# A Macaron block: the loop over chunks written out, another order of the engines' work, q/k/v in f32

### What is the reference?

```python
h = jax.nn.relu(jnp.einsum('bsh,hi->bsi', hidden_states, W1) + b1)
return jnp.einsum('bsi,ih->bsh', h, W2) + b2
...
qp = jax.nn.elu(jnp.einsum('bhcsd,hdf->bhcsf', q, proj)) + 1.0
kp = jax.nn.elu(jnp.einsum('bhcsd,hdf->bhcsf', k, proj)) + 1.0
kv = jnp.einsum('bhcsf,bhcsd->bhcfd', kp, v)
num = jnp.einsum('bhcsf,bhcfd->bhcsd', qp, kv)
z = 1.0 / (jnp.einsum('bhcsf,bhcf->bhcs', qp, ksum) + 1e-08)
...
x = x + 0.5 * _L0_ffn_ref(_layernorm(x, axis=-1), L0_ffn_W1, L0_ffn_b1, L0_ffn_W2, L0_ffn_b2)
x = x + _L0_attn_ref(_layernorm(x, axis=-1), L0_attn_w_qkv, L0_attn_w_out, L0_attn_b_out, L0_attn_proj)
x = x + 0.5 * _L0_ffn_ref(_layernorm(x, axis=-1), L0_ffn_W1, L0_ffn_b1, L0_ffn_W2, L0_ffn_b2)
```

### What was edited?

The loop is gone: all four chunks are written out, and what an engine does is a row of 32 slots, one for each head n of all chunks, with the same three duties in each (features of head n + 2, scores of head n, mix of head n - 1) and a `fill(c, s)` for slot s of chunk c that holds a piece of other work. In chunk c's eight slots stand FFN-A of chunk c + 2, LN and q/k/v of chunk c + 1, attention's end and LN and up products of FFN-B of chunk c - 1, and the down products of FFN-B of chunk c - 2. The prologue does FFN-A of chunks 0 and 1, and q/k/v of chunk 0. After the last slot come the down products of chunk 2, and chunk 3's end whole, without halves.

- `qk_packed`, `v_blocks` have two homes each, by c % 2; `x_b2`, `x1_bout`, `x2_b2` hold all tiles, x3 two chunks.
- S and O share one bank (SO); three banks G (GA, GB, GC) serve all the rest. Scores are copied one head at a time.
- q, k, v: `xnT1` stays in f32, with `wqk` and `wv_out` in f32. A q or k product is one 512-column f32 matmul, v four of 128 columns. ACT casts both q and k.
- v: ACT copies it once (`v_rows`); POOL multiplies it with a mask of the own block (`spread_v`, one TENSOR_TENSOR of 128x2176) into `v_blocks`.
- The six loads of `proj` go from ACT's queue to SP's; the constant rows of `qk_packed` are filled by DMA (`move_ones`) from a small tile instead of by memsets; x is loaded in four pieces.

```diff
-            def qk_product(tokens=slice(0, CHUNK)):
-
-                for g in range(2):
-                    mm = split_product(wide[0][:, g, tokens], wqk_hi[:, g, :], wqk_lo[:, g, :], 1, tokens)
...
+            def qk_product(c, g, bank):
+
+                wait(pe, xn_hi[1], c + 1)
+                pe.matmul(bank[:, tokens(c)], wqk[:, g, :], xnT1[:, tokens(c)], start=True, stop=True).then_inc(qk_sum, 1)
...
+            for n in range(HEADS * NC):
+                c, h = divmod(n, HEADS)
+                divided = h % HALF == 1
+                if not divided:
+                    if n:
+                        mix(n - 1)
+                    score(n)
+                if n + 2 < HEADS * NC:
+                    if n + 2 == HEADS:
+                        pe.wait_ge(ones_moved, 32)
+                    wait(pe, feat_ready, n + 1)
+                    feature_product(n + 2)
+                if divided:
+                    fill_before(c, h)
+                    mix(n - 1)
+                    score(n)
+                fill(c, h)
+            mix(HEADS * NC - 1)
+            pe.wait_ge(hidden_ready[1], NI * (NC - 2) + 2)
+            for i in range(NI):
+                ffn_down(1, NC - 2, i, GA)
+            turn_attn(NC - 1, GC)
+            out_product(NC - 1, SO)
+            turn_normed(2, NC - 1, GB)
...
+                if s == 0 and mid:
+                    norm_apply(1, c + 1, x1)
+                if s == 0 and new:
+                    normed_lo(0, c + 2, GB)
+                if s == 1 and older:
+                    ffn_b_residual(c - 2, GA)
+                if s == 2 and old:
+                    attn_residual(c - 1, GC)
+                if s == 3 and mid:
+                    qk_lo_part(c + 1, 0, GB)
+                    qk_lo_part(c + 1, 1, GC)
+                if s == 4 and old:
+                    norm_apply(2, c - 1, x2)
+                if s == 5 and c + 3 < NC:
+                    wait(dve, x_loaded[c + 3], 16)
+                    norm_stats(0, c + 3, x_in[:, rows(c + 3), :])
+                if s == 6 and old:
+                    normed_lo(2, c - 1, GA)
+                if s == 6 and new:
+                    ffn_a_residual(c + 2, GB)
+                if s == 7 and c + 3 < NC:
+                    norm_apply(0, c + 3, x_in[:, rows(c + 3), :])
...
+            for c in range(NC):
+                if c >= 1:
+                    reciprocal_root(2, c - 1)
+                    add_b2(c - 1)
+                if c + 1 < NC:
+                    spread_v(c + 1)
```

More of the change, by code:

```diff
@@ L318, in score @@
-            def score(c, h):
-                wait(pe, feat_ready, HEADS * c + h + 1)
-                if h and h % GROUP == 0:
-                    wait(pe, scores_out, NG * c + h // GROUP)
-                for t in range(NT):
+                    krows = slice(s * KROWS, (s + 1) * KROWS)
+                    mm = pe.matmul(wide[n % 2][:, s, tokens(c)], proj_packed[krows, h, :],
+                                   qk_packed[krows, c % 2, h, tokens(c)], start=True, stop=True)
+                mm.then_inc(feat_sum, 1)
@@ L552, in v_copy, with normed_hi @@
[L552 to L559 removed]
+            def normed_hi(k, c, bank):
+                wait(act, turned[k], c + 1)
+                nc.scalar.copy(xnT_hi[k][:, tokens(c)], bank[:, tokens(c)]).then_inc(xn_hi[k], 1)
@@ new lines, in _ @@
+            for i, bank in enumerate((W0A, W0B, GC, GA)):
+                relu(0, 1, i, bank)
+            normed_copy(0, GB)
+            qk_hi_copy(0, 0, W1A)
+            qk_hi_copy(0, 1, W1B)
+            act.wait_ge(rows_set, 2)
+            v_copy(0, SO)
+            act.wait_ge(minus_one_set, 1)
+            exp(0)
+            exp(1)
+            for n in range(HEADS * NC):
+                c, h = divmod(n, HEADS)
+                if h % HALF != 1:
+                    scores_copy(n)
+                if n + 2 < HEADS * NC:
+                    exp(n + 2)
+                if h % HALF == 1:
+                    scores_copy(n)
+                fill(c, h)
@@ L678, in norm_apply @@
-            def norm_apply(k, src, tiles=slice(0, NT)):
-                for t in range(tiles.start, tiles.stop):
-                    nc.vector.tensor_scalar(xn[k][:, t, :], src[:, t - tiles.start, :], mean[k][:, t:t + 1],
+                nc.vector.scalar_tensor_tensor(out=var_eps[k][:, 0:n], in0=gap_sq[k][:, 0:n], scalar=0.25,
+                                               in1=spread[k][:, 0:n], op0=ALU.mult, op1=ALU.add).then_inc(stat_part[k], 1)
+            def norm_apply(k, c, src):
+                wait(dve, rstd_ready[k], c + 1)
+                wait(dve, turned[k], c)
+                for t in range(TILES[c]):
+                    nc.vector.tensor_scalar(xn[k][:, t, :], src[:, t, :], mean[k][:, t:t + 1],
@@ new lines, in _ @@
+            ffn_a_residual(1, GB)
+            feature(0)
+            feature(1)
+            for n in range(HEADS * NC):
+                c, h = divmod(n, HEADS)
+                if h == 0 and c:
+                    divide(c - 1, 1)
+                if h == HALF:
+                    divide(c, 0)
+                if n + 2 < HEADS * NC:
+                    feature(n + 2)
+                fill(c, h)
+            divide(NC - 1, 1)
+            ffn_b_residual(NC - 2, GA)
+            attn_residual(NC - 1, SO)
```

1101 lines of the change are left out of this document (495 added, 606 removed).

### Where does the old version spend its time?

One profiled execution on the slowest core, in us unless ns is written; L12 is line 12 of the kernel. 1 busy time (PEld: TensorE's weight loads), 2 busy tenths in 40 slices (PEclk: granted clock), 3 DMA queues, 4 the chain that ended last, 5 costly groups with the idle time before them and its releaser, 6 DMA issues.

```text
span 176.8 us, 4637 instructions
## 1 busy us (share of the span) xinstructions
PE 135.2 (76%) x1899; PEld 103.4 (58%) x1899; DVE 113.8 (64%) x271; ACT 85.4 (48%) x132; POOL 33.8 (19%) x39
## 2 busy tenths in 40 slices
PE   0059758499965869799979879997887889948593
PEld 0049747266844567358746758774575646737493
DVE  6489669984569434954497569639855945652611
ACT  0417213487481218455665294857438429721160
POOL 5660179200002000700020025002000610000320
PEclk9999995559995675558999999999999969996999
DMA  5840003240000180000000710000062010000011
GB/s 169 244 122 0 2 0 122 82 155 0 4 4 0 52 310 0 0 0 4 4 2 4 304 55 30 29 0 0 0 247 109 0 59 4 4 4 0 0 59 59
DMA packets 10054, 9.91 MB, mean 56 GB/s; under 512 B 692, under 2 KB 6840, under 8 KB 10040
## 3 DMA queue, kind: packets, MB, share of 16 engines
q1 hardware_dynamic: 9168, 9.31, 15.1%
q10 hardware_dynamic: 872, 0.40, 0.8%
HBM read 2.36 MB, written 1.05 MB: 19 GB/s over the span
## 4 chain that ended last, share of the span: by engine, by line
PE 50%; DVE 29%; issue 8%; ACT 7%; ACTq 2%; POOL 1%; DVEq 0%; POOLq 0%
PE X L281 10%; DVE xn L681 7%; PE wide L307 6%; DVE feat L693 6%; PE S L327 4%; PE X L263 3%; ACT expo L537 3%; PE S L281 3%; DVE stats L660 3%; PE wide L263 3%; PE X L264 3%; PE X L265 2%; DVE qk_lo L780 2%; PE O L357 2%; ACTq L618 2%
## 5 line engine op out<-in xcount | busy, mean ns | idle before, releaser
L693 DVE SCALAR_TENSOR_TENSOR feat<-expo,wide 128x1024 f32<-128x1024 f32 x32 | 38.9, 1218 | 24.2 <-ACT expo L537 24.2
L537 ACT ACTIVATE expo<-wide,minus_one 128x1024 f32<-128x1024 f32 x32 | 35.3, 1116 | 15.0 <-PE wide L307 14.7
L867 POOL TENSOR_TENSOR rstd<-var_eps,minus_half 128x2 f32<-128x2 f32 (+2 forms) x13 | 12.5, 969 | 129.1 <-DVE var_eps L675 129.1
L281 PE MATMUL X<-w,hidden 128*128 128x128 f32 x176 | 22.8, 284 | 0.0
L327 PE MATMUL S<-feat 128*32 128x32 f32 x1024 | 14.9, 205 | 8.8 <-DVE feat L693 6.1
L327 PEld LDWEIGHTS S<-feat 128*32 128x32 f32 x1024 | 11.9, 118 | 16.6 <-issue 9.2
L281 PEld LDWEIGHTS X<-w,hidden 128*128 128x128 f32 x176 | 21.2, 197 | 0.5
L530 ACT ACTIVATE hidden<-X,b_cols 128x512 f32<-128x512 f32 x24 | 16.5, 689 | 9.8 <-PE X L265 9.6
L307 PE MATMUL wide<-qk_packed,proj_packed 64*128 64x512 f32 x64 | 17.6, 554 | 2.7 <-ACT v_blocks L558 2.5
L258 PE MATMUL X<-ident,xn 128*128 128x128 f32 x22 | 6.2, 384 | 11.4 <-DVE xn L681 11.4
L263 PE MATMUL X<-xnT_hi,w_hi 128*128 128x512 f32 (+1 forms) x24 | 13.3, 554 | 1.6 <-DVE xnT_lo L686 1.6
(11 more groups left out here) (104 smaller groups left out, 238.3 us busy)
## 6 DMA issues: line engine op xcount, KB each, us to landing
qk_packed<-qk_hi SPq DMA_DIRECT2D x16, 256.0 KB, 2.5
qk_packed<-qk_lo SPq DMA_DIRECT2D x8, 256.0 KB, 2.4
x_in<-in_L_attn_x_dram SPq DMA_DIRECT2D x1, 768.0 KB, 7.6
out_dram<-x SPq DMA_DIRECT2D x3, 256.0 KB, 2.3
w<-in_L_ffn_W_dram SPq DMA_DIRECT2D x2, 256.0 KB, 3.9
proj_rows<-in_L_attn_proj_dram ACTq DMA_DIRECT2D x6, 64.0 KB, 4.1
x_in<-in_L_attn_x_dram SPq DMA_DIRECT2D x1, 256.0 KB, 2.9
out_dram<-x SPq DMA_DIRECT2D x2, 128.0 KB, 1.8
```

The costliest lines, as they stand in the source:

```text
L281: mm = pe.matmul(bank[:, t * D:(t + 1) * D], hidden[k][:, i, t * P:(t + 1) * P], w2[:, i, :], start=(i == 0 and t == tiles.start), stop=(i ...
L537: nc.scalar.activation(expo[:, h % 2, :, :], wide[h % 2][:, :, :], ACT.Exp, bias=minus_one[:, 0:1]).then_inc(exp_done, 1)
L693: nc.vector.scalar_tensor_tensor(out=feat[:, h % FEAT_BUFS, :, :], in0=expo[:, h % 2, :, :], scalar=1.0, in1=wide[h % 2][:, :, :], op0=ALU ...
L867: nc.gpsimd.tensor_tensor(rstd[k][:, tiles], var_eps[k][:, tiles], minus_half[:, tiles], ALU.pow).then_inc(rstd_ready[k], 1)
```

### How long did it take before?

| | us |
|---|---|
| median of 3 runs (179.35 to 179.93) | 179.42 |
| the profiled execution | 178.63 |
| its span in the trace | 176.8 |
| PE busy | 135.2 |
| DVE busy | 113.8 |
| ACT busy | 85.4 |
| POOL busy | 33.8 |

### Faster or slower?

The edit saved 4.3% of the run time.

The changed kernel takes **171.42 us** in the median (171.15 to 174.59, four runs) against 179.38 for the kernel before beside it; the ratio is 0.957, 95% interval 0.948 to 0.966. Forecast was 173.0, in a range of 161 to 183, with faster at 0.73: right in sign and within 1%.

The account below looks back on a forecast made before the run. PE's waits at hand-overs were taken to bound the kernel. Start 38.5, chunks 26.7, 25.8, 28.9, 17.9 and tail 30.6 make 168.4; plus 2.0 for hand-overs, 1.8 around the span and 0.8 to the median: 173.0 us, range 161 to 183.

Parts of the forecast that it names:

- The bound: Whole kernel: no engine is full, PE leads and waits at hand-overs; filling its waits with another chunk's work gains.
- The prices: PE in q, k, v: 0.87 us per f32 q or k matmul, 0.25 per v matmul; q and k +0.35 a chunk.
- The POOL step: POOL's multiplication into v_blocks, each chunk: 5.4 us, bounds 1.9 and 15.3.
- Rival 2: POOL's multiplication takes p us, long enough to block DVE: 173.0 + 3.5 x (p - 5.4), slower from 7.2; chance 0.15.
- the signs that I named: Right if POOL's multiplication takes 5 to 6 us, LN products beside it 4 to 5, tail 27 to 33.
- Whom it blocks: DVE's LN products of the second FFN wait up to 4.7 us for POOL's multiplication, and DVE's queue with them.
- Rival 1: POOL's multiplication is short or LN products slip ahead: 3.4 and 2.3 us go, about 167; chance 0.22.
- The start: Up to the first score: 38.5 us, with a 3 us PE bubble before chunk 1's up products; gain 4.3.
- Chunks: The loop's four chunks: 26.7, 25.8, 28.9 and 17.9 us, with 2.7 of block and 2.3 of half clock in chunk 2.
- my signs of being wrong: Multiplication above 7 us, clock 0.5 in chunk 1, 512-column f32 matmul above 1.04, DVE's exp waits as before.
- The tail: From the last score on: about 27 us plus 3.6 for half clock, 30.6 against 20.4 before.
- The 2.0 for forgotten hand-overs: Added to the sum of 168.4 because hand-laying forgets hand-overs: one fiftieth of the loop, giving a span of 170.4.

Follow-up runs that it names:

- the late one: The changed kernel with POOL's multiplication into v_blocks waiting until DVE has made the LN products beside it: 166.07 us, ratio 0.929.
- the halves: The changed kernel with the last FFN-B in two halves of 256 tokens and b2 added behind the last LN products: 168.84 us, ratio 0.962.

### Why was the prediction right, point by point?

**The bound.** PE's waits, not its work, were the thing to gain, as read from the earlier trace rows: PE's busy time stayed and the loop lost 13.4 us, laid out as 12.3. The experiments bear this out: q, k and v in F32R change nothing that shows in the new order. The order was not undone by itself; that the rest of the gain is its work is read from the stretches. That f32 alone brings 4 us in the old one I had not foreseen; I had priced it at 0 to 1 us of PE per chunk and had not thought of the clock.

**The prices.** q and k in f32: 0.955 per matmul, forecast 0.87, bounds 0.70 to 1.0; the upper bound was the nearer. v: 0.27 for 0.25. Over four chunks that is 1.0 us too cheap, 0.7 of it q and k.

**The POOL step.** 3.88 us against my 5.4. The bounds of 1.91 and 15.3 held it; the row nearest in operation, 2.5 ns an element for 512, does not scale to 2176 (1.8 ns). The Trainium skill (GPSIMD Engine Reference, section 3.1) would have given 4.8 as an estimate, also too high. Rival 2 fell with this, and the doubled multiplication shows that it was a real rival: 7.8 us of POOL per chunk gives 183, on the other side of before. My 173.0 + 3.5 x (7.8 - 5.4) was 181.4. Of the signs that I named, an instruction of 5 to 6 us was thus missed, and of the groups beside it only one in chunks 1 and 2 has 4 to 5 us.

**Whom it blocks.** Right in place and mechanism: the groups of 4.68, 4.20 and 2.93 us stand where I put them, and disappear when the multiplication starts later. The size less so. Laid out were 0.7 us in chunk 1, and in chunk 2 2.7 of waiting and 2.3 of half clock behind it. Measured, at equal mean clock, are nothing in chunk 1 and 3.15 in chunk 2, of which 0.5 is waiting and some 2.6 half clock: PE's other work covered the block better than I had it, also because POOL's instruction is 1.5 us shorter, and the clock did most of the harm. Rival 1, "the lock hardly bites", was not the case as it stands, since the products do take 4.2 and 2.9 us instead of 1.1; but PE waits little for them. In chunk 0 I had DVE pushed back by the POOL step. It was not: beside the multiplication (55.13 to 59.02) a feature operation took 1.22 us and the statistics 0.86, as elsewhere. The two-input kind of the Trainium skill's rule (SBUF - State Buffer, Who interferes with whom), of which no row of before spoke, now has rows that agree: the `gap` subtraction of 3.37 us beside the doubled multiplication, and one of 0.27 instead of 0.17 with the late one (at 33.29, ending at 33.56, POOL's at 29.66 + 3.88 = 33.54).

**The start.** 38.5 laid out, first score 39.6 in the profiled execution, 36.75 in that of the halves, which has the same start. The clock makes the 2.9 us between them: in after the up products of chunk 0 start 0.43 apart to their end at 14.9, in the halves only up to 12.7, and after is 1.3 us late when those of chunk 1 begin (22.2); these take 4.5 instead of 2.9. Both have the same hole of 2.68 us of PE ahead of these.

**Chunks.** 0 and 1 together were 2.3 too short; how that divides hangs on the cut, as said above. From 64.2 to 68.2 us PE waits 3.95 for the LN products of chunk 3, and behind that the clock is 0.50 up to 73.6. I had the first in part, by a wrong cause: it is DVE's own order, as the edit that moves these products shows (3.95 becomes 0.74 and 2.21). The second I had not, although a granted clock of 0.5 in chunk 1 stood among my signs of being wrong; it held for 5.5 of 31.2 us. Chunk 2 was 1.3 too long, for the reasons above. Chunk 3 was off by 0.1.

**The tail** is the term that was mis-sized most: 33.0 against 30.6. PE in after, at the three places that matter:

```profile
141.00 0.79 PE L271 MATMUL G<-xnT_hi,w_hi 128*128 128x512 f32 x1 [0.59 <-DVE xnT_lo L662]
...
157.30 1.24 PE L263 MATMUL G<-ident,xn 128*128 128x128 f32 x4 [4.92 <-DVE xn L657]
159.94 0.79 PE L271 MATMUL wide<-xnT_hi,w_hi 128*128 128x512 f32 x1 [1.40 <-DVE xnT_lo L662]
```

The largest hole, 4.92, I had right: from the end of the output product (152.38) to the end of the LN products (158.01) are 5.6 us, laid out 5.7. Too short was what stands ahead of it. From the last score to the first up product of chunk 2 pass 1.2 us, part of it a wait for `xnT_lo`, which the sum does not have. And the two groups of up products take 5.0 and 5.3 us instead of 2.8 and 2.9, 0.43 per matmul as in the earlier trace rows: 4.6 more, where I had added 3.6 for half clock. The last down steps take 4.1 for sixteen matmuls, the price of full clock. The 2.0 for forgotten hand-overs was too small for the profiled execution, whose stretches exceed mine by 4.4, and about right for the others (spans of 169.3 to 169.7 against 170.4). Some of the closeness of 171.4 and 173.0 is thus luck, errors that cancel: POOL's step and the wait in chunk 2 too long, the wait around 66 us, the half clock behind it and the tail too short.

### What carries over to other kernels?

When an order is unrolled to fill one engine's waits, lay out the end as carefully as the loop: here 12.6 of 16.6 us went back in the tail, and writing the last stage in halves and ordering its residuals brought 7 of them back (tail 26.0 instead of 33.0). Before a step is moved to an idle engine, look at which instructions of the busy engine will run beside it; a wait of a few us on the idle engine, which costs it nothing, can be worth more than the move. A hole in PE's row costs its own length and can cost more in half clock behind it (0.5 and 2.6 us in chunk 2), so the clock by slices belongs to each comparison of two orders.

### What did the runs show of the hardware?

- The same program's time follows the mean clock it was granted: before, 175.0 us at 0.892 and 180.8 at 0.847. This scatter of 3% is larger than several of the effects sought here, and an edit can act mostly through it (f32 in before: 4.0 us, of which 0.35 a turn at full clock).
- The same hole is not always followed by half clock: behind 2.68 us without work in the start, matmuls of 512 columns start 0.43 apart in after (from 22.84 us) and 0.23 in the halves. And the record of the clock says 1.00 from 9.6 to 14.9 us in after, where they start 0.43 apart.
- Four LN products that run into a long POOL instruction end 0.1 to 0.9 us behind it, whatever its length: 2.9 to 4.7 us beside 3.9, 6.6 to 8.4 beside twice 3.9, 2.1 beside a POOL addition of 1.26, 1.1 alone. A subtraction of four elements with both inputs in SBUF waits too (3.37 for 0.17 us); feature operations, with one input in PSUM, do not (1.22 us).
- An elementwise POOL product of 2176 elements with two repeated operands costs 3.88 us, 1.8 ns an element; a plain addition of 512 elements 2.5 ns.
- Padding that kept PE busy for 3.7 us did not lift the clock of the up products behind it: 0.50 still, with holes of 1.35 and 1.40 us in between.
